# Gathering two tiles ahead, merging the stores, and rearranging the start of an interaction kernel

### Which function is being tuned?

```python
e = jnp.stack([tbl_f[ids[:, f]] for f in range(39)], axis=1)      # 512 x 39 x 16
x0 = xk = e
for idx, (W, b) in enumerate(params):                             # 3 layers, 128 outputs each
    z = relu(einsum('bhd,bkd,hks->bsd', x0, xk, W) + b[None, :, None])
    if idx != 2:
        xk = z[:, :64, :]
        direct.append(z[:, 64:, :])
    else:
        direct.append(z)
logit = sum(concatenate(direct, axis=1), axis=-1)                 # 512 x 256
h = relu(concatenate([logit, dense_ctx], 1) @ W_top1 + b_top1)
y = relu(h @ W_top2 + b_top2) @ W_top3
```

### What does the change do?

GpSimd gathers tile t+2 in tile t instead of tile t+3: row group 0 is carried at the end of the tile before, groups 1 to 4 stand behind the four products of layer 1, and groups 5 to 9 behind the one of layer 0. In tile 0 five groups of tile 2 are gathered ahead of the loop and five behind the first five products; the eight and two further groups of tile 3 that stood in tile 0 are gone from it, but for one at its end. The nine stores of a tile become two, each writing five copies from a source repeated with stride 0. Quad 0 of tile 0 is loaded as two transfers of two chunks with a semaphore for the first. TensorE runs 18 products into an unused accumulator before layer 0 of tile 0, and 12 behind it. VectorE itself writes tile 0's layer 1 factor to PSUM, which ScalarE made by two activations and a copy; ScalarE now writes the SBUF factor behind it.

```diff
-GATHERS_AFTER = [(0, 1), (1, 2), (2, 3), (3, 4), (4, 9), (9, 9), (9, 9), (9, GJ), (GJ, GJ), (GJ, GJ)]
-FIRST_GATHERS = GJ - PL[1]
-FIRST_GATHERS_AFTER = [(0, 0)] * PL[1] + [(0, 8), (8, 8), (8, 9), (9, 9), (9, GJ), (GJ, GJ)]
+GATHERS_AFTER = [(1, 2), (2, 3), (3, 4), (4, 5), (5, GJ)] + [(GJ, GJ)] * (P_TILE - 5)
+CARRY = 1
+FIRST_GATHERS = 5
+FIRST_GATHERS_AFTER = [(5, 6), (6, 7), (7, 8), (8, 9), (9, GJ)] + [(GJ, GJ)] * (P_TILE - 5)
+FIRST_IDLE, SECOND_IDLE = 18, 12
...
-                for copy in range(COPIES):
-                    parts = P if copy < COPIES - 1 else LAST_GP
-                    sp.dma_start(bass.AP(tensor=a.tensor, offset=a.offset + copy * FIELDS * N, ap=[[m, parts], [1, m]]),
-                                 gathered[0:parts, odd, 0:m]).then_inc(x0_stored[odd], 16)
-                for copy in range(COPIES - 1):
-                    ...
+                for parts, columns, first in ((P, slice(0, m), 0), (REST_GP, slice(m, m + DIM), FIELDS_FULL * N)):
+                    n = columns.stop - columns.start
+                    sp.dma_start(bass.AP(tensor=a.tensor, offset=a.offset + first,
+                                         ap=[[n, parts], [FIELDS * N, COPIES], [1, n]]),
+                                 gathered[0:parts, odd, columns].rearrange("p (o n) -> p o n", o=1)
+                                 .to_broadcast([parts, COPIES, n])).then_inc(x0_stored[odd], 16)
...
-            for q in range(QUADS):
+            load_chunks(0, 0, 0, WIDE, first_pair_in)
+            load_chunks(0, 0, WIDE, QUAD - WIDE, quad_in[0][0])
+            for q in range(1, QUADS):
                 load_quad(0, 0, q)
...
+                    store(sp.snap(t + 2), i % 2, sp.snap(turn + (i // 2 + 1)))
                     refill(t, i % 2, sp.snap(turn + i // 2))
-                    store(sp.snap(t + 3), 1 - i % 2, sp.snap(turn + 2))
...
-                        if not j:
-                            pool.wait_ge(x0_stored[odd], stored)
-                            number_rows(at(pool, t, 1, ahead), odd)
-                            pool.sem_clear(row_numbers)
-                        gather(odd, j)
+                        gather(parity, j)
+                if carries:
+                    pool.wait_ge(x0_stored[1 - parity], stored)
+                    gather_tile(at(pool, t, 1, 3), 1 - parity, CARRY)
...
-            evacuate(0, 0, 0, S[0])
+            act.wait_ge(split_used, S[0])
+            act.wait_ge(direct01_free, 1)
+            relu(direct01[lower, :], acc[0][lower, :], 0, lower)
+            act.wait_ge(xk_in_psum[1], 1)
+            relu(xk_sb[lower, 0, :], acc[0][upper, :], 0, upper)
+            relu(xk_sb[upper, 0, :], acc[0][upper, :], 0, upper).then_inc(xk_in_sbuf[1], 1)
...
+            dve.wait_ge(split_used, S[0])
+            for rows in (slice(0, HALF), slice(HALF, P)):
+                last = nc.vector.tensor_scalar(xk_ps[0][rows, :], acc[0][HALF:P, :], bias[HALF:P, 0:1], 0.0,
+                                               ALU.add, ALU.max)
+            last.then_inc(xk_in_psum[1], 1)
...
+            def idle_products(count):
+                for _ in range(count):
+                    nc.tensor.matmul(acc[1][:, :], w_hi[0][:, 0, 0, :],
+                                     w_hi[0][:, 0:WIDE].rearrange("p i j s -> p (i j s)"), start=True, stop=True)
             pe.wait_ge(w_split, 3)
+            pe.wait_ge(x0_stored[0], STORED_INC)
+            idle_products(FIRST_IDLE)
             contract(0, 0, S[0], -S[0], PL[0], -PL[0], 0)
+            idle_products(SECOND_IDLE)
```

More of the change, by code:

```diff
@@ L55 @@
 REST_GP = (FIELDS - FIELDS_FULL) * TB
-LAST_GP = 96
-X0_ROWS = FIELDS * (COPIES - 1) + LAST_GP * GJ_FULL // TB
-assert FIELDS_FULL * TB == GJ_FULL * P and REST_GP <= P and LAST_GP * GJ_FULL % TB == 0
+X0_ROWS = FIELDS * COPIES
+assert FIELDS_FULL * TB == GJ_FULL * P and REST_GP <= P
 assert X0_ROWS >= P + max(QUAD_ROW) + STEP * (QUAD - 1)
@@ L89 @@
 assert CHUNKS0 <= EARLY_QUADS * QUAD
-GATHERS_AFTER = [(0, 1), (1, 2), (2, 3), (3, 4), (4, 9), (9, 9), (9, 9), (9, GJ), (GJ, GJ), (GJ, GJ)]
-FIRST_GATHERS = GJ - PL[1]
-FIRST_GATHERS_AFTER = [(0, 0)] * PL[1] + [(0, 8), (8, 8), (8, 9), (9, 9), (9, GJ), (GJ, GJ)]
+GATHERS_AFTER = [(1, 2), (2, 3), (3, 4), (4, 5), (5, GJ)] + [(GJ, GJ)] * (P_TILE - 5)
+CARRY = 1
+FIRST_GATHERS = 5
+FIRST_GATHERS_AFTER = [(5, 6), (6, 7), (7, 8), (8, 9), (9, GJ)] + [(GJ, GJ)] * (P_TILE - 5)
 assert len(GATHERS_AFTER) == len(FIRST_GATHERS_AFTER) == P_TILE
+FIRST_IDLE, SECOND_IDLE = 18, 12
+assert WIDE * WIDE * LAYER == N and S[0] >= WIDE
 H1, H2 = 512, 256
@@ L167, in build @@
         other_in = [sem(f"other_in{parity}") for parity in range(2)]
+        first_pair_in = sem("first_pair_in")
         quad_in = [[sem(f"quad_in{parity}{q}") for q in range(QUADS)] for parity in range(2)]
@@ L222, in build @@
         QUAD_INC = 16
-        STORED_INC = 16 * (2 * COPIES - 1)
+        STORED_INC = 32
         block = ctx.enter_context(nc.Block())
@@ L246, in store, with load_chunks @@
                 m = GJ_FULL * DIM
-                for copy in range(COPIES):
-                    parts = P if copy < COPIES - 1 else LAST_GP
-                    sp.dma_start(bass.AP(tensor=a.tensor, offset=a.offset + copy * FIELDS * N, ap=[[m, parts], [1, m]]),
-                                 gathered[0:parts, odd, 0:m]).then_inc(x0_stored[odd], 16)
-                for copy in range(COPIES - 1):
-                    sp.dma_start(bass.AP(tensor=a.tensor, offset=a.offset + (copy * FIELDS + FIELDS_FULL) * N,
-                                         ap=[[DIM, REST_GP], [1, DIM]]),
-                                 gathered[0:REST_GP, odd, m:m + DIM]).then_inc(x0_stored[odd], 16)
-            def load_quad(t, parity, q):
[L258 to L263, removed]
+                for parts, columns, first in ((P, slice(0, m), 0), (REST_GP, slice(m, m + DIM), FIELDS_FULL * N)):
[4 more added lines that the diff above has]
+                                 .to_broadcast([parts, COPIES, n])).then_inc(x0_stored[odd], 16)
+            def load_chunks(t, parity, c, k, loaded):
+                a = x0_dram[t, 0]
+                sp.dma_start(x0_pairs[:, parity, c:c + k, :],
+                             bass.AP(tensor=a.tensor, offset=a.offset + (QUAD_ROW[c // QUAD] + STEP * (c % QUAD)) * N,
+                                     ap=[[N, P], [STEP * N, k], [1, N]])
+                             ).then_inc(loaded, 16)
+            def load_quad(t, parity, q):
+                load_chunks(t, parity, QUAD * q, QUAD, quad_in[parity][q])
             store(0, 0, 0)
@@ L275, in _ @@
                 load_quad(1, 1, q)
-            store(2, 0, 1)
             def refill(t, parity, half):
@@ L289, in refill @@
                     load_quad(after_next, parity, q)
+            store(2, 0, 1)
             refill(0, 0, 0)
-            store(3, 1, 1)
             with sp.Fori(0, (TILES - 4) // 2) as turn:
@@ L295, in _ @@
                     t = sp.snap(turn * 2 + i)
+                    store(sp.snap(t + 2), i % 2, sp.snap(turn + (i // 2 + 1)))
                     refill(t, i % 2, sp.snap(turn + i // 2))
-                    store(sp.snap(t + 3), 1 - i % 2, sp.snap(turn + 2))
+            store(TILES - 1, (TILES - 1) % 2, (TILES - 1) // 2)
             refill(TILES - 3, (TILES - 3) % 2, (TILES - 3) // 2)
@@ L323, in multiply, with gather_tile @@
                                         over_chunks(xk[:, parity, :], k), ALU.mult).then_inc(plain_ready, 1)
-            def gather_tile(t, rows=GJ):
-                number_rows(t, t % 2)
+            def gather_tile(t, odd, rows=GJ):
+                number_rows(t, odd)
                 pool.sem_clear(row_numbers)
                 for j in range(rows):
-                    gather(t % 2, j)
+                    gather(odd, j)
             pool.wait_ge(first_ids_loaded, 16)
-            gather_tile(0)
+            gather_tile(0, 0)
             pool.wait_ge(ids_loaded, 16)
-            gather_tile(1)
+            gather_tile(1, 1)
             pool.wait_ge(other_in[0], OTHER_INC)
@@ L339, in _ @@
             pool.wait_ge(x0_stored[0], STORED_INC)
-            gather_tile(2, FIRST_GATHERS)
+            gather_tile(2, 0, FIRST_GATHERS)
             def tile(t, parity, half):
@@ L348, in tile @@
                 next_other = at(pool, half, OTHER_INC, OTHER_INC * (1 + parity))
-                ahead, odd = 3, 1 - parity
                 first = isinstance(t, int) and t == 0
-                gathers = not (isinstance(t, int) and t + ahead >= TILES)
+                gathers = not (isinstance(t, int) and t + 2 >= TILES)
+                carries = not (isinstance(t, int) and t + 3 >= TILES)
                 stored = at(pool, half, STORED_INC, STORED_INC * (1 + parity))
@@ L370, in tile @@
                     multiply(layer, i, n, parity if layer else 1 - parity)
-                    if first and n < PL[1]:
-                        gather(0, FIRST_GATHERS + n)
```

(21 more changed lines are left out.)

### Where does the old version spend its time?

How to read it: one execution, slowest core, us unless ns; L and a number is a source line. 1 busy time by engine, 2 the same in 40 slices (tenths; PEclk the granted TensorE clock), 3 DMA queues, 4 the chain that set the end, 5 groups by cost and what they waited for, 6 DMA issues and landing times.

```text
span 640.4 us, 7593 instructions
## 1 busy us (share of the span) xinstructions
PE 597.6 (93%) x2004; PEld 377.0 (59%) x2004; DVE 552.5 (86%) x498; ACT 348.0 (54%) x433; POOL 518.6 (81%) x340
## 2 busy tenths in 40 slices
PE   0069899999999999999999999999999999999998
PEld 0046566666656666666666666666666666666553
DVE  1379979999999999999999999999999999999550
ACT  3254636565564747466555747465655647465322
POOL 5678999989898998989899998989898956748250
PEclk9989999999999999999999999999999999999999
DMA  9678181644628091735637190825537180902000
GB/s 224 183 265 320 23 316 48 244 131 153 219 72 299 16 337 21 271 101 176 197 108 263 35 337 3 298 74 203 170 141 230 62 307 0 327 17 71 1 0 0
DMA packets 74957, 100.25 MB, mean 157 GB/s; under 512 B 16033, under 2 KB 30369, under 8 KB 74946
## 3 DMA queue, kind: packets, MB, share of 16 engines
q1 hardware_dynamic: 65248, 94.18, 42.8%
q10 hardware_dynamic: 4578, 4.66, 2.7%
q0 software_dynamic: 5120, 1.29, 1.7%
HBM read 94.10 MB, written 6.00 MB: 156 GB/s over the span
## 4 chain that ended last, share of the span: by engine, by line
PE 87%; POOL 8%; issue 2%; DMA 2%; SPq 1%; ACT 0%; POOLq 0%
PE acc L623 38%; PE acc L632 30%; PE acc L637 15%; POOL gathered L313 5%; POOL plain L322 3%; PE split L692 1%; DMA gathered<-tables,rows_now 1%; DMA x_scratch<-gathered 1%; PE split L647 1%; DMA ids_sb<-ids 0%; PE acc L647 0%; SPq L249 0%; PE xk_ps L647 0%; PE split L643 0%; PE xk_ps L697 0%
## 5 line engine op out<-in xcount | busy, mean ns | idle before, releaser
L322 POOL TENSOR_TENSOR plain<-x_pairs,xk_sb 128x1024 f32<-128x1024 f32 x144 | 341.0, 2393 | 44.2 <-ACT xk_sb L428 43.2
L423 ACT CAST prod_hi<-split 128x1024 fp32r<-128x1024 f32 x224 | 223.7, 1014 | 200.8 <-DVE split L536 197.6
L536 DVE TENSOR_TENSOR split<-x_pairs,xk_ps 128x1024 f32<-128x1024 f32 x224 | 273.3, 1227 | 34.6 <-DMA x_pairs<-x_scratch 8.0
L623 PE MATMUL acc<-plain,w_plain 128*128 128x512 f32 x608 | 286.3, 595 | 3.0 <-POOL plain L322 3.0
L545 DVE TENSOR_TENSOR prod_lo<-split,prod_hi 128x1024 fp32r<-128x1024 f32 x224 | 272.3, 1219 | 14.0 <-ACT prod_hi L423 14.0
L632 PE MATMUL acc<-prod_hi,w_lo 128*128 128x512 f32 x448 | 236.4, 528 | 37.6 <-ACT prod_hi L423 37.6
L313 POOL DMA_INDIRECT gathered<-tables,rows_now x160 | 154.0, 962 | 47.1 <-issue 32.7
L632 PE MATMUL acc<-prod_hi,w_hi 128*128 128x512 f32 x448 | 177.1, 395 | 0.0
L623 PEld LDWEIGHTS acc<-plain,w_plain 128*128 128x128 f32 x608 | 115.1, 190 | 93.0 <-issue 76.2
L637 PE MATMUL acc<-prod_lo,w_hi 128*128 128x512 f32 x448 | 140.5, 395 | 0.0
L632 PEld LDWEIGHTS acc<-prod_hi,w_lo 128*128 128x128 f32 x448 | 85.3, 190 | 85.8 <-issue 72.0
(11 more groups left out here) (31 smaller groups left out, 49.0 us busy)
## 6 DMA issues: line engine op xcount, KB each, us to landing
x_pairs<-x_scratch SPq DMA_DIRECT2D x80, 1024.0 KB, 7.2
x_scratch<-gathered SPq DMA_DIRECT2D x64, 72.0 KB
gathered<-tables,rows_now POOLq DMA_INDIRECT x160
x_other<-x_scratch SPq DMA_DIRECT2D x32, 80.0 KB
x_other<-x_scratch SPq DMA_DIRECT2D x16, 96.0 KB
x_scratch<-gathered SPq DMA_DIRECT2D x64, 6.0 KB
wt_sb<-wt ACTq DMA_DIRECT2D x2, 512.0 KB, 4.5
x_scratch<-gathered SPq DMA_DIRECT2D x16, 54.0 KB
```

Of the source, the lines that this page charges most:

```text
L322: nc.gpsimd.tensor_tensor(plain[:, plain_buffer(g), 0:k, :], x0_pairs[:, parity, c:c + k, :], over_chunks(xk[:, parity, :], k), ALU.mult). ...
L423: nc.scalar.copy(prod_hi[:, buf, 0:k, :], split[:, psum_buffer(g), 0:k, :]).then_inc(hi_ready, 1)
L536: nc.vector.tensor_tensor(split[:, psum_buffer(g), 0:k, :], x0_pairs[:, parity, c:c + k, :], over_chunks(xk_ps[parity][:, :], k), ALU.mult ...
L623: last = nc.tensor.matmul(out, w_plain[layer][:, g, j, :], plain[:, slot, j, :], start=start, stop=False)
```

### How long did it take before?

| what | value |
|---|---|
| median of the timed runs | 643.3 us |
| profiled execution, and its span | 642.25 us, 640.4 us |
| TensorE busy | 597.6 us (93%) |
| VectorE, GpSimd busy | 552.5 us (86%), 518.6 us (81%) |
| GpSimd product, two chunks / one chunk, mean | 2393 ns / 1294 ns |
| VectorE split / low part, mean | 1227 ns / 1219 ns |
| ScalarE high part, mean | 1014 ns |
| one gather on GpSimd, mean | 962 ns |
| TensorE waits from 87 us to the end | none listed |

### What was expected?

From about 87 us TensorE never waits, so only the start can shrink: about 4 us from an earlier layer 1, 3.0 us of GpSimd waits and perhaps 1 us in layer 2, together 8 us; 635.5 us, range 632 to 639.5.

### What happened to the run time?

Change in run time: -1.0%.

The changed kernel takes 637.22 us (median of 6 runs, 635.21 to 639.91) beside 643.93 us for the kernel before on the same chip: ratio 0.9897, 95% interval 0.9875 to 0.992, so 6.7 us less. The profiled execution took 635.21 us with a span of 633.4 us, 7.0 us under the span before.

A forecast was written before the change was run, and what follows sets the result against it.

The forecast's parts named there:

- TensorE waits for nothing after 87 us: Whole kernel: from about 87 us TensorE runs a fixed stream of products, so only the start before it can be shortened.
- The 3.0 us of TensorE's waits for GpSimd in layer 2 of tile 0 go: Layer 2 of tile 0: with nine gathers fewer ahead of it, TensorE's 3.0 us of waiting for GpSimd disappear.
- The loads start 1.5 us sooner by the merged stores: Start: nine stores issue in 4.1 us, two bigger ones in an estimated 2.2 to 2.6; loads start about 1.5 us sooner.
- brings VectorE's first product 1.5 us sooner still: Start of tile 0: a pair of chunks is half a quad, so VectorE's first product gains another 1.5 us.
- the stores' share: Layer 0 of tile 0: the third split group needs quad 1, so it gains only the merged stores' about 1.5 us.
- saves 0.7 us: End of layer 0, tile 0: VectorE's evacuation takes two half operations instead of two activations and a copy, 0.7 us less.
- let layer 0 end 1.5 us sooner after its last low part: Layer 0 of tile 0: idle products raise the granted clock, so it ends about 1.5 us sooner after its last low part.
- VectorE enters layer 1 near 38 us: Tile 0: VectorE enters layer 1 near 38 us instead of 42.13; TensorE follows 2.4 us later, about 4 us earlier.
- the three terms: Start of tile 0: 1.5 us from the stores, 1.5 from the end of layer 0, 0.7 from VectorE's evacuation.
- The low clock in layer 1 costs 3 us: Layer 1 of tile 0: a clock below full cost some 3 us, little of it counted as gain.
- Layer 2 gains perhaps 1 us more: Layer 2 of tile 0: perhaps 1 us gained beyond the 3.0 us of GpSimd waits.
- The strongest way to slower: Tile ends: number and gather (about 2 us) delay layer 1; 1 us in each of 13 tiles gives 648 us; slower 0.04.

### Why the prediction held in direction and range, and where its sum was off

The main cause of the gain is that GpSimd no longer gathers tile 3 between its products in tile 0. With that part alone the kernel took 639.18 us against 643.53, 4.4 us less; in its trace TensorE's first product of tile 1 came 2.9 us sooner after SyncE's first store (65.46 instead of 68.35 us), and the rest of the 4.4 is not explained. With everything else of the change but the old gathers it took 642.58 us against 643.53, which its interval does not tell from no gain. So the gathers are the condition for the other parts.

The second cause is the merged stores. With the gathers moved and the stores merged the kernel took 637.24 us against 644.44, 7.2 us less, and the whole change took 637.22 and 638.04 us in two timings. The intervals of the two partial kernels overlap (0.9900 to 0.9944 and 0.9874 to 0.9928); in their traces the merged stores brought tile 1 forward by 2.7 us more (62.81 instead of 65.46 us). No kernel with the merged stores alone was timed.

The forecast was 635.5 us, 8 us less, within 632 to 639.5. Point by point:

- *TensorE waits for nothing after 87 us, so only the start can be shortened.* Right. Before and after, the profiled executions need 553.7 us from tile 1 to the end.
- *The 3.0 us of TensorE's waits for GpSimd in layer 2 of tile 0 go.* Right: 3.2 us less from layer 2 of tile 0 to tile 1. Eight row groups of tile 3 had stood between GpSimd's product of layer 0 and its first one of layer 2, and TensorE waited 2.6 us there. (Ahead of layer 2 there are eight gathers fewer, not the nine of the forecast.) With the rest of the change and the old gathers that wait was 3.96 us: an earlier start of the other engines turned into a longer wait.
- *The loads start 1.5 us sooner by the merged stores.* Mis-sized, too low: 2.0 us (21.59 against 23.58 us). The two merged stores were estimated at 2.2 to 2.6 us of issue; they took 0.95 us, where nine took 4.1 us. The Trainium skill's "DMA: Bandwidth & Descriptors", section "Rules for kernel authors", says to join many small transfers into a large one; this trace agrees, with those two numbers. Not all of the 3.2 us saved in issuing reached the loads, which wait until the stores have landed: they start 2.3 us after the last issue has ended (19.28 to 21.59), where it was 1.1 us before (22.52 to 23.58).
- *Loading quad 0, the first four chunks, as two pairs brings VectorE's first product 1.5 us sooner still, but the third split group (two chunks that VectorE multiplies, ScalarE rounds to a high part and VectorE completes with a low part) waits for quad 1 and gains only the stores' share.* Right in the mechanism: the first product came 3.6 us sooner, 2.0 of them with the loads, and the third group started 13.1 us after the first store with the pairs and 13.4 us without them. The share was mis-sized: the third group came 2.9 us sooner (31.45 against 34.33 us).
- *VectorE evacuates the accumulator of layer 0 into its own factor for layer 1, which saves 0.7 us.* Mis-sized: 0.46 us. From the evacuation's start to VectorE's next product it took 1.58 us (36.87 to 38.45) against 2.04 us (40.09 to 42.13).
- *The idle products, 18 before layer 0 of tile 0 and 12 behind it, let layer 0 end 1.5 us sooner after its last low part.* This is the step that failed. From the end of the last low part to the evacuation it took 1.9 us after (34.99 to 36.87) and 2.2 us before (37.87 to 40.09), only 0.3 us less, and the bursts did not bring even that: without them the changed kernel took the same 1.9 us, and with them alone the kernel before took 2.4 us. In the kernel before, TensorE was at its full pace again by the end of layer 0: four products from 38.75 us on start 0.23 us apart, where earlier ones start 0.43 apart. What the burst speeds up is the early part, in which TensorE then waits for VectorE's groups. Without the bursts the changed kernel took 637.35 us.
- *VectorE enters layer 1 near 38 us, and TensorE follows 2.4 us later, 4 us sooner than before.* VectorE entered it at 38.45 us, 3.7 us sooner, which is what the three terms add up to; but this is luck, as they missed in opposite directions: 2.9 us instead of 1.5 up to the last low part, 0.3 instead of 1.5 for the end of layer 0, and 0.5 instead of 0.7 for the evacuation. TensorE began 3.4 us sooner, as it followed after 2.7 us: ScalarE first fills GpSimd's factor (38.45 to 39.83 us) and starts its first high part 1.5 us behind VectorE instead of 1.3.
- *The low clock in layer 1 costs 3 us, but little of it is a gain.* Right that little of it is a gain. From layer 1 to layer 2 of tile 0 it takes 22.7 us in the changed kernel and 22.75 us without the idle products, at a granted clock of 0.66 in the stretch from 40 to 50 us. Layer 2 can't start before VectorE is through its nine split groups and ScalarE has written the next factor. With the granted clock at 1.00 TensorE waits instead.
- *Layer 2 gains perhaps 1 us more.* Wrong: 0.2 us beyond the wait.
- *The strongest way to slower: numbering and a gather ahead of each tile's first product, 1 us in 13 tiles.* Did not happen; no wait for GpSimd is listed after 78 us.

So 3.4 + 0.4 + 3.2 = 7.0 us in the profiled pair, where 8 were forecast. The timed median lies a little lower, at 6.7 us. In a second profiled execution of the changed kernel, and in the one without the idle products, the stretch from tile 1 to the end took 555.3 instead of 553.7 us, by slower products in the last layers, which the change leaves as they were (below). The spread of the timed executions goes with their mean granted clock: 1.000 for 635.21 and 635.37 us, 0.997 for 637.21 and 637.22, 0.995 and 0.989 for 639.43 and 639.91. That it is these last layers which make the spread is likely but not shown, since only one execution per run has a trace.

### What carries over to other kernels?

When an engine of low share holds up the busiest one in a single place, look at what else stands in its program ahead of that place; work that is due two tiles later need not stand there. Take that away first, because until then a shorter start only lengthens the wait at it. Before a clock is bought with idle work, ask who would be waited for next at full clock: here VectorE, so the faster products brought nothing (637.22 and 638.04 us with the idle products, 637.35 us without).

### What did the runs show of the hardware?

A transfer with five copies took about the issue time of a single copy: 0.95 us for two such transfers, 0.48 us each, against 4.1 us for nine single ones, 0.46 us each.

TensorE's clock fell behind one wait and not behind another as long. In the kernel before with the idle products added, four products behind a wait of 2.60 us for GpSimd took 3.67 us, at a granted clock of 0.57 from 72.2 to 76.2 us; in the kernel before, the same four took 1.98 us behind a wait of 2.59 us, at 1.00. What went before the wait differed: another wait of 1.29 us close ahead of it in the first, a dense row of products in the second.

It also fell where no wait of TensorE is listed. In the last layers the eight products of the logits with the dense weights took 3.68 us in the changed kernel's first trace and 5.38 us in two others, with a granted clock of 0.50 from 621 to 623 us. Ahead of them stood four products of 16 rows and eight of 32 columns, in the fast trace too. The row of the changed kernel, then of the one without idle products:

```profile
618.80 3.68 PE L669 MATMUL split<-logits,wt_sb 128*128 128x512 f32 x8
```

```profile
619.25 5.38 PE L669 MATMUL split<-logits,wt_sb 128*128 128x512 f32 x8
```

The difference of 1.7 us is the whole of what the end took longer (555.3 - 553.7 = 1.6). In the six other traces of this case, the kernel before among them, the eight products took 3.68 us. Why the clock fell in some executions and not in others stays open.
